# Two transformer layers on one core: tanh forms in the feed-forward, another row order for queries and keys, another order of the head's work

### What does this kernel compute?

```python
x = x + L0_attn(layernorm(x))   # rotary q and k, softmax(q k^T / sqrt(8)) v, then w_o
x = x + L0_ffn(layernorm(x))    # h = gelu(x @ bw1.T + b1), 512 wide; h @ bw2.T + b2
                                # bw = w + (mean(|w|) * sign(w) - w), by rows of w
x = x + L1_attn(layernorm(x))   # as above, with other weights and rotary angles
x = x + L1_ffn(layernorm(x))    # silu(x @ wg.T) * (x @ wu.T), 384 wide; @ wd.T
                                # wg, wu, wd = int32 weights / 127
```

### What does the change do?

Queries and keys: the 48 rows were ordered by product and then by dimension, so that a transfer wrote eight neighbouring partitions; they are now ordered by dimension and then by product, and a transfer writes eight partitions that lie six apart.

Feed-forward: Gelu is replaced with its tanh approximation. ScalarE writes u, half of the hidden value; GpSimd makes the cubic argument in three passes; ScalarE takes Tanh; VectorE makes (tanh + 1) times u. Silu becomes (tanh(gate / 2) + 1) times gate on VectorE, with the factor 1/2 in the down weights, and gate and up stand in the two banks of one slot of the ring of the maxima. Every chunk has a position of its own, and no position is left without exponentials.

Head: the weights are loaded behind the input, before the first unit; three norms, the split of the first queries and the first cosines are done by VectorE, the first angles and the first split of keys by GpSimd; the weights are prepared earlier and the angles of later blocks later. Values: at a position with a side job of the listed kinds the product with the values is made in one piece behind the job, instead of in two halves.

```diff
 FIXED = {
-    -1: [("stats", 0, 0, 0), ("angle", 0, 0), ("angle", 0, 2, 0), ("norm", 0, 0, 0), ("sin", 0, 0), ("xt", 0, 0, 0),
-         ("cos", 0, 0), ("stats", 0, 1, 0), ("angle", 0, 1), ("sin", 0, 1), ("q", 0, 0), ("k", 0, 0), ("qs", 0, 0),
-         ("ks", 0, 0), ("kload", 0, 0, 0, 1, 2), ("v", 0, 0), ("qload", 0, 0, 0, 1, 2), ("norm", 0, 1, 0), ("xt", 0, 1, 0), ("masks",),
-         ("cos", 0, 1), ("table",), ("stats", 0, 2, 0), ("stats", 0, 3, 0), ("angle", 0, 2, 1)],
-    0: [("q", 0, 1), ("angle", 0, 2, 2), ("qs", 0, 1)],
-    1: [("k", 0, 1), ("ks", 0, 1), ("kload", 0, 1, 0, 1, 2), ("wload",), ("angle", 0, 3, 0)],
-    2: [("v", 0, 1), ("angle", 0, 3, 1)],
-    3: [("angle", 0, 3, 2)],
-    4: [("sin", 0, 2), ("sin", 0, 3), ("angle", 1, 0, 0)],
-    5: [("angle", 1, 0, 1)],
-    6: [("angle", 1, 0, 2)],
-    7: [("sin", 1, 0)],
-    8: [("cos", 0, 2), ("norm", 0, 2, 0)],
-    11: [("cos", 0, 3)],
-    12: [("xt", 0, 2, 0)],
+    -1: [("stats", 0, 0, 0), ("angle", 0, 0, 0), ("norm", 0, 0, 0), ("angle", 0, 0, 1, 2), ("xt", 0, 0, 0), ("stats", 0, 1, 0),
+         ("angle", 0, 1), ("sin", 0, 0), ("cos", 0, 0), ("sin", 0, 1), ("masks",), ("angle", 0, 2, 0),
+         ("q", 0, 0), ("k", 0, 0),
+         ("qs", 0, 0), ("qload", 0, 0, 0, 1, 2), ("ks", 0, 0), ("kload", 0, 0, 0, 1, 2), ("v", 0, 0),
+         ("norm", 0, 1, 0), ("xt", 0, 1, 0), ("cos", 0, 1), ("table",), ("stats", 0, 2, 0), ("stats", 0, 3, 0),
+         ("angle", 0, 2, 1, 2), ("turn", 0), ("sign",)],
+    0: [("q", 0, 1), ("qs", 0, 1)],
+    1: [("k", 0, 1), ("ks", 0, 1), ("kload", 0, 1, 0, 1, 2)],
+    2: [("v", 0, 1)],
+    3: [("sin", 0, 2)],
+    4: [("bin", 0)],
+    6: [("turn", 1)],
+    7: [("cos", 0, 2), ("norm", 0, 2, 0)],
+    8: [("bin", 1)],
+    10: [("xt", 0, 2, 0)],
+    11: [("turn", 2)],
+    13: [("deq",)],
     14: [("q", 0, 2), ("qs", 0, 2)],
     16: [("k", 0, 2), ("ks", 0, 2)],
     17: [("v", 0, 2)],
-    18: [("cos", 1, 0)],
-    19: [("turn", 0)],
-    20: [("sign",), ("bin", 0)],
-    22: [("bin", 1)],
-    23: [("deq",)],
+    18: [("turn", 3)],
+    19: [("angle", 0, 3, 0)],
+    20: [("angle", 0, 3, 1)],
+    21: [("angle", 0, 3, 2)],
+    22: [("turn", 4)],
+    23: [("sin", 0, 3)],
     24: [("norm", 0, 3, 0)],
-    25: [("turn", 1)],
-    27: [("turn", 2)],
-    28: [("xt", 0, 3, 0)],
+    25: [("cos", 0, 3), ("turn", 5)],
+    26: [("angle", 1, 0, 0)],
+    27: [("angle", 1, 0, 1)],
+    28: [("angle", 1, 0, 2), ("xt", 0, 3, 0)],
+    31: [("sin", 1, 0)],
+    38: [("cos", 1, 0)],
     30: [("q", 0, 3), ("qs", 0, 3)],
     32: [("k", 0, 3), ("ks", 0, 3)],
...
-E_REST = set()
+GELU_C = float(np.sqrt(2.0 / np.pi))
...
-EARLY = {"out", "q", "k", "proj", "down", "at", "xt", "v", "maxt", "turn", "spread", "up"}
+EARLY = {"out", "q", "k", "proj", "down", "at", "xt", "v", "maxt", "turn", "spread", "up", "gelu"}
+WHOLE_JOBS = {"xt", "q", "k", "v", "at", "proj", "up", "down", "turn", "spread", "out"}
...
+DOWN_GAP = (4, 2)
...
-        if ei < last and p not in rest:
+        if ei < last:
             n, t = STEPS[ei]
             if n in m_end and p >= m_end[n] + LEAD:
                 e_at[p] = STEPS[ei]
@@ -199,14 +205,17 @@
             q = put(p + 3, ("xt", l, b, int(what == "ffn")))
             if what == "ffn":
                 q += 1
-                chunks = list(range(CHUNKS[l]))
-                for group in (chunks[:CHUNKS[l] // 2], chunks[CHUNKS[l] // 2:]):
-                    q = put(q, *[("up", l, b, c) for c in group])
-                    rest.add(q)
+                for c in range(CHUNKS[l]):
+                    q = put(q, ("up", l, b, c))
+                    if l == 0:
+                        side[q + 1].append(("cube", l, b, c))
+                        side[q + 2].append(("tanh", l, b, c))
+                        side[q + 3].append(("gelu", l, b, c))
                 for half in range(2):
-                    q = put(q + 2 - half, ("down", l, b, half))
+                    q = put(q + (DOWN_GAP[l] if half == 0 else 1), ("down", l, b, half))
+                    if l == 0:
+                        side[q + 1].append(("stats", 1, b, 0, half))
                 if l == 0:
-                    side[q + 1].append(("stats", 1, b, 0))
                     waiting.append((q + 1, "prep", 1, b))
...
+WHOLE = {p for p in POSITIONS if any(job[0] in WHOLE_JOBS for job in SIDE[p])}
...
             for job in side_jobs(p, turn == 0):
-                if job[0] in E_JOBS:
+                gated = job[0] == "up" and job[1] == 1
+                if job[0] in E_JOBS and not gated:
                     e_use[job] = e
                     e += E_JOBS[job[0]]
-                if job[0] in M_JOBS or (job[0] == "up" and job[1] == 1):
+                if job[0] in M_JOBS or gated:
                     m_use[job] = m
                     m += 1
...
-BY_DVE = {("ks", 0, 0), ("ks", 0, 1)}
-TURNED_BY_DVE = {("angle", 0, 0), ("angle", 0, 1), ("cos", 0, 1)}
+BY_DVE = {("ks", 0, 1)}
+SPLIT_BY_DVE = {("qs", 0, 0)}
+TURNED_BY_DVE = {("angle", 0, 1), ("cos", 0, 0), ("cos", 0, 1)}
+NORM_BY_DVE = {("norm", 0, 0, 0), ("norm", 0, 1, 0), ("norm", 1, 0, 1)}
...
+        CUBE = T12["qs"]
...
+        def root(eng, link, job):
+
+            kind, l, b, which = job
+            v, y, z, m = (LN[:, n, :] for n in range(4))
+            eng.wait_ge(stats_ready, STATS_NO[("stats", l, b, which) + ((1,) if l == 1 and not which else ())] + 1)
+            if NORM_NO[job] >= 1:
+                eng.wait_ge(normed, NORM_NO[job])
+            if job in SEED_NO:
+
+                eng.tensor_scalar(v, MV[:, TPB * b:TPB * (b + 1), 1], EPS, None, ALU.add).then_inc(var_ready, 1)
+                eng.wait_ge(root_seeded, SEED_NO[job] + 1)
+            else:
+                link(eng.tensor_scalar(v, MV[:, TPB * b:TPB * (b + 1), 1], EPS, None, ALU.add))
+                link(eng.tensor_tensor(y, v, MINUS_HALF[:, :], ALU.pow))
+            link(eng.tensor_tensor(z, y, y, ALU.mult))
+            link(eng.tensor_tensor(z, z, v, ALU.mult))
+            link(eng.tensor_scalar(z, z, -0.5, 1.5, ALU.mult, ALU.add))
+            link(eng.tensor_tensor(y, y, z, ALU.mult))
+            link(eng.tensor_scalar(m, MV[:, TPB * b:TPB * (b + 1), 0], -1.0, 0.0, ALU.mult, ALU.add))
+            link(eng.tensor_tensor(m, m, y, ALU.mult))
 
...
-                            at = HALF * e + DH * n
-                            eng.dma_start(dst[at:at + DH, :, :], SPL[kind][HALF * e:HALF * (e + 1), term, :])\
+                            at = HALF * e + n
+                            eng.dma_start(dst[at:at + PARTS * (DH - 1) + 1:PARTS, :, :],
+                                          SPL[kind][HALF * e:HALF * (e + 1), term, :])\
...
             load_inputs()
+            load_weights()
...
-            def product(n, t, half):
+            def product(n, t, half, whole):
+
                 l, b, g = UNITS[n]
                 kt, q0 = exp_step(n, t)
                 w = BLK - q0
                 mid = P * (w // P + 1) // (2 * P) * P
-                lo, hi = ((0, mid), (mid, w))[half]
-                if half == 0:
+                lo, hi = (0, w) if whole else ((0, mid), (mid, w))[half]
+                if whole and half == 0:
+                    return
+                if half == 0 or whole:
...
-                    pe.matmul(PS[:, m_bank(M_USE[job]), :], WUT[:, P * c:P * (c + 1)], XNT[:, :],
-                              start=True, stop=True).then_inc(m_full, 1)
-                w = (W1T, WGT)[l][:, P * c:P * (c + 1)]
-                pe.matmul(PS[:, e_bank(E_USE[job]), :], w, XNT[:, :], start=True, stop=True).then_inc(e_full, 1)
+                    bank = m_bank(M_USE[job])
+                    pe.matmul(PS[:, bank, :], WGT[:, P * c:P * (c + 1)], XNT[:, :], start=True, stop=True)\
+                      .then_inc(gate_full, 1)
+                    pe.matmul(PS[:, bank + 1, :], WUT[:, P * c:P * (c + 1)], XNT[:, :], start=True, stop=True)\
+                      .then_inc(m_full, 1)
+                else:
+                    pe.matmul(PS[:, e_bank(E_USE[job]), :], W1T[:, P * c:P * (c + 1)], XNT[:, :], start=True, stop=True)\
+                      .then_inc(e_full, 1)
...
             def gate_times_up(job):
                 l, b, c = job[1:]
                 use = M_USE[job]
+                bank = 2 * (use % 2)
+                dve.wait_ge(gate_ready, GATED_NO[job] + 1)
+                g = GT[:, c % GATES, :]
+                dve.scalar_tensor_tensor(out=g, in0=g, scalar=1.0, in1=PS[:, bank, :], op0=ALU.add, op1=ALU.mult)\
+                   .then_inc(gated, 1)
+                dve.wait_ge(gated, GATED_NO[job] + 1)
                 dve.wait_ge(m_full, use + 1)
-                dve.wait_ge(e_read, E_USE[job] + 1)
                 if c == 0 and last_down(l, b):
                     dve.wait_ge(m_full, last_down(l, b))
-                dve.tensor_tensor(HT[:, c, :], GT[:, c % GATES, :], PS[:, 2 * (use % 2), :], ALU.mult).then_inc(m_read, 1)
```

(88 more changed lines are left out.)

21 lines of the change are left out of this document (8 added, 13 removed).

### What does the profiler show before the change?

The page is one execution under the profiler, slowest core; times in us unless marked ns, Lnnn a source line. Parts: engine busy times, 40 slices in busy tenths (PEclk is TensorE's granted clock), DMA queues, the critical chain, the costliest instruction groups (busy, mean ns, idle before and its releaser), DMA issues. The chain is left out here.

```text
span 1074.1 us, 21788 instructions
## 1 busy us (share of the span) xinstructions
PE 938.9 (87%) x8821; PEld 352.3 (33%) x8821; DVE 744.2 (69%) x907; ACT 694.8 (65%) x1339; POOL 286.3 (27%) x535
## 2 busy tenths in 40 slices
PE   3259798999989999899999888989999889999984
PEld 1023233333343333332333343334322332333442
DVE  6364686568758898779988757886998869852111
ACT  2015546666656885669888655785887758879751
POOL 7585744151223001251010206210110100110411
PEclk9567788999889998999999989999999989999987
DMA  2450403022003000001000202200000000000000
GB/s 64 52 112 9 54 14 48 2 34 28 1 1 50 12 2 2 1 16 16 1 3 2 32 1 32 30 2 11 2 2 2 2 10 2 2 2 2 1 11 10
DMA packets 22027, 18.25 MB, mean 17 GB/s; under 512 B 2664, under 2 KB 21800, under 8 KB 21928
## 3 DMA queue, kind: packets, MB, share of 16 engines
q1 hardware_dynamic: 19384, 15.21, 9.1%
q10 hardware_dynamic: 2544, 1.65, 1.0%
HBM read 2.76 MB, written 1.05 MB: 4 GB/s over the span
## 5 line engine op out<-in xcount | busy, mean ns | idle before, releaser
L1038 ACT ACTIVATE probs<-ps 128x512 f32<-128x512 f32 (+2 forms) x1152 | 587.1, 575 | 215.0 <-PE ps L638 203.2
L897 DVE TENSOR_REDUCE max_parts<-ps 128x2 f32<-128x1024 f32 (+1 forms) x512 | 582.5, 1184 | 141.6 <-PE ps L616 77.0
L664 PE MATMUL ps<-probs,v_cols 128*32 128x256 f32 (+1 forms) x4864 | 359.4, 376 | 2.5 <-POOL probs L1237 2.0
L1237 POOL TENSOR_SCALAR_AFFINE_SELECT probs<-probs 128x512 f32<-128x512 f32 x128 | 81.2, 637 | 420.6 <-ACT probs L1038 420.6
L616 PE MATMUL ps<-k_rows,q_rows 48*128 48x512 bf16 (+3 forms) x832 | 167.0, 367 | 25.1 <-DMA k_rows<-ks_terms 14.1
L638 PE MATMUL ps<-q_rows,k_rows 50*128 50x512 bf16 (+3 forms) x832 | 166.0, 366 | 24.5 <-DMA q_rows<-neg_max_rows 9.3
L664 PEld LDWEIGHTS ps<-probs,v_cols 128*32 128x32 f32 x4864 | 106.0, 110 | 173.5 <-issue 100.2
L638 PEld LDWEIGHTS ps<-q_rows,k_rows 50*128 50x128 bf16 x832 | 44.8, 94 | 177.8 <-ACT probs L1038 119.4
L638 PE MATMUL ps<-q_rows,k_rows_early 50*128 50x512 bf16 (+1 forms) x448 | 97.3, 368 | 5.7 <-ACT probs L1038 3.6
L616 PE MATMUL ps<-k_rows_early,q_rows 48*128 48x512 bf16 (+3 forms) x448 | 90.6, 364 | 1.5 <-DVE max_parts L897 1.5
L890 DVE TENSOR_REDUCE max_parts<-ps 128x4 f32<-128x1024 f32 (+1 forms) x64 | 61.1, 956 | 42.1 <-PE ps L620 42.1
(11 more groups left out here) (172 smaller groups left out, 660.3 us busy)
## 6 DMA issues: line engine op xcount, KB each, us to landing
q_rows<-qs_terms SPq DMA_DIRECT2D x96, 64.0 KB
k_rows<-ks_terms SPq DMA_DIRECT2D x48, 64.0 KB
k_rows<-ks_terms ACTq DMA_DIRECT2D x24, 64.0 KB
k_rows_early<-ks_terms SPq DMA_DIRECT2D x24, 64.0 KB
x_res<-in_L_attn_x SPq DMA_DIRECT2D x4, 256.0 KB, 5.5
q_rows<-neg_max_rows SPq DMA_DIRECT2D x64, 4.0 KB
out_x<-x_res SPq DMA_DIRECT2D x4, 256.0 KB, 2.3
w_t<-in_L_ffn_w SPq DMA_DIRECT2D x2, 256.0 KB, 3.9
```

The source lines that it names most:

```text
L664: last = pe.matmul(PS[32 * j:32 * (j + 1), O_BANK, q0 + lo:q0 + hi], VX[:, l, kt, v:v + 32], PR[:, s, at + lo:at + hi], start=(kt == 0 and ...
L897: dve.tensor_reduce(MX[:, c, q, 2 * pair:2 * pair + 2], PS[:, 2 * (use % 2):2 * (use % 2) + 2, 0:w], AX.X, ALU.max).then_inc(m_read, 1)
L1038: act.activation(PR[:, slot + i, 0:w_all], PS[:, E_BANK0 + use % E_BANKS, 0:w_all], ACT.Exp, scale=SCALE)\
L1237: pool.affine_select(out=v, in_=v, compare_op=ALU.is_ge, fill=0.0, base=0, pattern=pattern, channel_multiplier=-1).then_inc(masked, 1)
```

### What were the times without the change?

| | |
|---|---|
| median of 3 runs | 1075.84 us (1075.79 to 1076.87) |
| the profiled execution | 1075.84 us, span in the profile 1074.1 us |
| TensorE matmuls busy | 938.9 us (87% of the span) |
| VectorE busy | 744.2 us (69%) |
| ScalarE busy | 694.8 us (65%) |
| GpSimd busy | 286.3 us (27%) |
| mean granted TensorE clock | 0.92 of full speed |

### What was predicted before the run?

TensorE was taken to set the pace through the middle of the kernel. Gains of 21 - 6 + 7 + 3 = 25 us, plus some 4 us for fewer half-speed stretches, gave about 1047 us, 1022 to 1070 in eight cases of ten.

### What happened to the run time?

Change in run time: -3.8%.

| | before | after |
|---|---|---|
| median | 1075.82 us (1075.45 to 1076.87, 4 runs) | 1035.01 us (1031.72 to 1038.39, 4 runs) |
| ratio | | 0.9619, 95% interval 0.9583 to 0.9656 |
| span of the profiled execution | 1074.1 us | 1030.0 us |
| TensorE busy | 938.9 us | 919.7 us |
| VectorE busy | 744.2 us | 782.2 us |

The change saves 40.8 us by the medians. The profiled execution is the fastest of the four after the change, so the two traces differ by 44.1 us. Of these, 19.2 us are TensorE's busy time and 24.9 us its idle time.

A forecast was written before the change was run, and what follows sets the result against it.

The forecast's parts named there:

- Feed-forward: Feed-forward blocks inside the run: fewer table loads and no resting positions give 3 us for each of seven blocks, 21 us.
- Products in one piece: Products with the values made in one piece instead of two halves: counted as nothing.
- Table loads: ScalarE's function table: Tanh and Exp need no reload between them, two Sin jobs bring four back; net 13 fewer, 17 us.
- the term for the resting positions: The two resting positions of each feed-forward block go; counted inside the 3 us per block, with no size of its own.
- The added passes: Feed-forward: 28 new VectorE passes, 24 us, and 16 more Tanh; most lies in slack, 6 us does not.
- strongest way to the other side: VectorE in order behind Tanh delays the maxima at 28 chunks, 42 us against 29 saved, 1089 us; slower overall 0.12.
- Fewer half-speed stretches: TensorE running slow less often after its waits: some 4 us gained.
- Row transfers: Head: rows six partitions apart may spread each transfer, saving half of TensorE's 14.1 us wait for first keys, 7 us.
- Normalising on VectorE: Head: normalising on VectorE, where TensorE waits 14.9 us for the first normalised tile, gives perhaps 3 us.

### Why was the prediction right, and where its steps were wrong?

The kernel became 40.8 us faster (1075.8 to 1035.0 us). The prediction had said faster, 1047 us, and the time lies in its range. That the total came near is in part luck: three gains that were set too low (the feed-forward, the row transfers, the products in one piece) stood against a cost that was set too low and a gain that did not come.

**The main cause.** The feed-forward blocks stop ScalarE less, and the rows of queries and keys reach their place sooner. The first has two parts. Writing Tanh in place of Gelu and Silu in the kernel before, with nothing else changed, removed 17 table loads and 17.5 us. Giving every feed-forward chunk a position of its own, with no position that leaves the Exps out and the down jobs further behind, was worth some 23 us (1040.2 us with the old positions against 1016.8 us, both with the gelu cut to one Tanh). Against these stand 18 us that the gelu's passes on GpSimd cost, so some 23 us are left of the feed-forward. The second is worth 16 to 20 us: the new row order alone, in the kernel before, saved 16.1 us, and taking it out of the changed kernel cost 19.9 us. Products in one piece were worth 6.5 us. The sum, 17.5 + 16.1 + 23.5 + 6.5 - 17.9 = 45.7 us, is 4.9 us above what was measured; the intervals of the single runs are some 3 to 7 us to each side, and the parts overlap.

**Table loads: right.** The prediction counted 13 fewer loads, with Tanh in Exp's table and four loads more for two Sin jobs; the trace has 7 instead of 20. The Trainium skill (ScalarE: Activation LUTs, on table sets) lists tanh in the set of exp, and the trace agrees: no load stands between a Tanh and an Exp.

**Feed-forward: mechanism right, size wrong by a factor of two.** The prediction counted 21 us for loads and resting positions (those that leave the Exps out) together, 3 us for each of seven blocks. The loads alone were 17.5 us, and the positions some 23 us. The step that failed is the term for the resting positions, which it put into the 3 us without a row. With the old positions ScalarE stood 37.2 us in front of the activations of the feed-forward, with the new ones 11.0 us, and the Exps left over were done later in a row. The two profiled executions differ by 20.5 us: 13.2 us are TensorE's busy time (927.2 against 914.0 us) and 7.3 us its idle time. What makes up the busy part stays open, and so does how much of the whole comes from dropping the rests and how much from spreading the chunks, since one run changed both.

**The added passes: wrong in size, and wrong about the engine.** The prediction had 6 us, for 28 new passes of VectorE and the second passes of ScalarE. The number and length of VectorE's passes were right (16 of 898 ns and 12 of 687 ns, 22.6 us in sum, against 24 us), but the step left GpSimd's three passes for each gelu chunk out of the sum, and these cost 18 us. None of the 18 us that these runs can tell is VectorE's or ScalarE's own pass at the gelu: with GpSimd's three passes left out, and ScalarE's Tanh and VectorE's pass kept, the kernel took 1017.1 us, as it did with all of them left out (1016.8 us). In the trace of the changed kernel Tanh waits 9.4 us in sum for GpSimd, at most 2.36 us at once. ScalarE works in order, so each such wait also holds the Exps behind it. In one gelu block TensorE then waits 1.71 us, and the next sixteen products take 3.78 us at a granted clock of 0.50, instead of 2.05 us at 1.00. Three of the four gelu blocks have such a slow half, and none without GpSimd's passes. The 38 us around this block have a granted clock of 0.90, and of 1.00 without these passes. The prediction had named this kind of failure as its strongest way to the other side, an engine that stands in order behind another; but it put it on VectorE behind Tanh, and what the traces show is ScalarE behind GpSimd. VectorE stood 3.6 us in sum behind the Tanh of the gelus and 21.3 us behind that of the gates; before, it stood 32.9 us in front of the products with the gates, and what the present wait costs was not measured.

**Fewer half-speed stretches: not settled.** The prediction added 4 us for them. The mean granted clock rose from 0.92 to 0.937, but no run sets this gain apart from the others.

**Row transfers: mechanism right, size too low.** The prediction took half of the one wait of TensorE of 14.1 us for the first keys, 7 us; 16 to 20 us were measured. With the new order alone 4.2 us of this wait are left, so 9.9 us went. It left out two later waits of 6.5 us each, at 76 and 118 us, of which 1.4 us are left: for one of them the trace names a small transfer of maxima, which is issued behind rows of queries and keys on the same queue; for the other it names nothing. With the old order in the changed kernel all three waits are there (8.4, 6.4 and 6.3 us), and with the new order 0.8 and 0.3 us of the later two are left. The queue's share of the DMA engines' time fell from 9.1% to 5.3% for the same 15.21 MB. The Trainium skill (SBUF — State Buffer, on the DMA port swizzle) says that the bandwidth of a transfer depends on how many of the memory's 16 ports its partitions reach; the trace agrees in direction, 16.1 us for the order of the rows alone, but no run here shows the ports.

**Normalising on VectorE: wrong.** It was to give 3 us. The first tile reached TensorE at 15.28 us instead of 14.88 us, and with the old positions and the old division of the head's work put back the changed kernel took 1034.0 us, no more than with the new ones (1035.0 us). The 3 us had no row behind them. VectorE's four passes for the first tile took 3.54 us, with GpSimd at work beside them, against 2.84 us on GpSimd before; in the last block, where GpSimd stood still, VectorE's four took 1.11 us.

**Products in one piece: wrong.** The prediction counted them as nothing; making the products with the values in two halves again cost 6.5 us, with 728 more matmuls and 9.5 us more of TensorE's busy time.

### What carries over to other kernels?

When a pass is added on a spare engine, look at which engine reads its result and what stands behind that read in order: here three passes, 3.1 us together for each chunk, on an engine that was busy for 27% of the span held up Exps on another, and cost 17.9 us, as much as the removed table loads gave (17.5 us). When a transfer becomes faster, add up every wait that ends with it or with a transfer issued behind it, not only the largest one. And when an activation no longer needs a table load, look at the positions kept free for it too: here doing without them and spreading the chunks was worth some 23 us, with the gelu cut to one Tanh.

### What did the runs show of the hardware that was not expected?

The queue that carries most of the row transfers (64 KB each, from one place of the on-chip memory to another) was busy for 9.1% of the DMA engines' span when each wrote eight neighbouring partitions, and for 5.3% when each wrote eight partitions six apart, with the same 19384 packets and 15.21 MB.

VectorE's normalising pass of 128x128 took about 0.88 us (3.54 us for four) while GpSimd worked, and 0.28 us (1.11 us for four) while it stood still. The Trainium skill (SBUF — State Buffer, Terms) has a port pair that VectorE and GpSimd share and that blocks the loser; the trace agrees in direction, but no run here separated it from other causes. The gelu's pass on VectorE took 898 ns on average beside GpSimd's three passes, and 685 ns with these left out.

GpSimd's 128x512 float32 passes took 1039 ns with one tile multiplied by itself and 1303 ns with two different ones, on average over 16 each.
